# Two-layer graph attention and a graph convolution on one core: row preparation placed between the units of the first attention's first block, x loaded first, the norm's scaling moved to GpSimd

## The chip, the cores and the metric

The kernel runs on one core of a Trainium2 chip. The metric is the device time in microseconds (us), the median of several executions. Engines are named as in the profile: PE is TensorE, DVE is VectorE, ACT is ScalarE, POOL is GpSimd, SP is SyncE. SPq, ACTq and POOLq are the parts of an engine that issue DMAs.

## What is computed

x has 4096 rows of 128 numbers, adj is a 4096 x 4096 matrix of zeros and ones. Cut to what matters:

```python
def gat_layer(h, adj, W, b):
    att = h @ h.T / sqrt(128)
    A = softmax(where(adj > 0, att, NEG), axis=1) * 0.5
    A = A.at[d, d].add(0.5)
    nf1 = sum(adj[:, 0] != 0)          # the first nf1 rows attend to themselves alone
    A = where((d < nf1)[:, None], 0.0, A); A = A.at[d, d].set(where(d < nf1, 1.0, A[d, d]))
    return relu(A @ (h @ W.T + b))

h = relu(layernorm(x))
x = x + gat_layer(gat_layer(h, adj, W0, b0), adj, W1, b1)
h = relu(layernorm(x))
a_hat = adj + eye; dinv = sum(a_hat, axis=1) ** -0.5
x = x + ((a_hat * dinv[:, None] * dinv[None, :]) @ h) @ Wg.T + bg
```

## The kernel before, in words

All engines run programs written out by hand, each in a fixed order, with semaphores between them. Rows are taken in 32 tiles of 128 and in 8 groups of 4 tiles (512 rows). The numbers of h are held transposed, as a sum of two parts (`high`, `low`), so that a product takes three matmuls (`product3`, lines 853 to 855).

**Preparation.** Four DMAs on ACT's queue (line 371) load x, 8 tiles each; behind them on the same queue come the three weights (line 374) and the biases (line 376). For each quarter of x, DVE makes mean and variance (lines 506, 510, 514), ACT takes the root (line 390, a Sqrt), and DVE makes the reciprocal and scales the 8 tiles into `h_in` (lines 520, 523). PE turns a group of `h_in` into a PSUM bank (line 861), ACT writes its relu to `high` (line 394), and DVE the rest to `low` (line 530). From these PE makes the features of the first layer, 12 matmuls for a group (`make_feat`), and DVE adds the bias and stores them in `feat` (line 537). One column of adj is counted to find the rows that attend (lines 570 to 583; one small matmul, line 903). PE begins the attention only when all 8 groups of `low` and `feat` are ready.

**First attention.** 8 blocks of 512 query rows, each with 16 units of 256 key rows. A unit is: six matmuls for the scores (128x512), one exponential on ACT (line 445), one multiplication with the mask on DVE (line 727), and `mix`, 8 matmuls in the source that show as 16 in the trace, into `pAcc` (line 926). PE issues the scores of unit g+1 ahead of the mix of unit g. Behind the exponential of each unit ACT makes one `cast_adj` (line 384, with an accumulator read). POOL adds the groups of `feat` up (`total_feat`, line 335, into `mixed`), PE sums them over the partitions at unit 8 (`sum_feat`, line 882), and DVE makes `tiny_row` from that at unit 10.

**The adjacency.** adj arrives in 128 pieces of 128 x 1024 (`load_adj`, line 247, three buffers). ACT casts a piece to bytes into one of two `nat` buffers (line 384), and SP issues a transposing DMA into `adjT` (`turn_adj`, line 256). SP's order is strict: turn k, then load k+3. A cast k waits for the landing of turn k-2. The multiplication of unit 4n waits for pieces 4n to 4n+3. Before the attention six pieces (`LEAD`) are cast.

After the first attention come the second attention (the same units, no casts), and the convolution (lines 805, 1001, 1002), which the change doesn't touch.

Of the kernel before, what the change touches and what calls it, by code (L numbers as in the profile page):

```python
# [5 lines left out]
ALU = mybir.AluOpType  # L6
ACT = mybir.ActivationFunctionType
# [16 lines left out]
def build(nc, x, adj, W0, b0, W1, b1, Wg, bg, out):  # L24
# [25 lines left out]
    with ExitStack() as ctx:  # L50
# [49 lines left out]
        square, _, _ = place("square", [P, RT, P], F32, offset=lowT_at)  # L100
        W1T_high, _, o = place("W1T_high", [P, P], F32R, offset=o)
# [11 lines left out]
        feat_total = mixed  # L113
# [22 lines left out]
        x_std, _, o = place("x_std", [P, NJ], F32, offset=o)  # L136
# [23 lines left out]
        x_loaded, w_loaded, bias_loaded, col0_loaded = each("x_loaded", 4), sem("w_loaded"), sem("bias_loaded"), sem("col0_loaded")  # L160
        zeroed, consts_ready, node_ready = sem("zeroed"), sem("consts_ready"), sem("node_ready")
        x_stats_made, x_means_made, x_var_ready = sem("x_stats_made"), sem("x_means_made"), sem("x_var_ready")
        x_std_ready, x_rstd_ready, h_ready = sem("x_std_ready"), sem("x_rstd_ready"), sem("h_ready")
# [29 lines left out]
        LN = 4  # L193
        LT = NJ // LN
# [17 lines left out]
        def feat_bank(L, grp):  # L212
            return pAcc[:, grp % 2, :] if L == 0 else group_bank(grp)
# [4 lines left out]
        def adj_tile(b, t):  # L218
            return adj_unit(b, t // 2)[:, t % 2, :]

# [21 lines left out]
        def _(sp):  # L242
# [71 lines left out]
        def _(pool):  # L314
# [8 lines left out]
            nc.gpsimd.memset(feat[:, :, E:W], 1.0).then_inc(feat_ones, 1)  # L323
            pool.wait_ge(feat_ones, 1)
            pool.wait_ge(consts_ready, 3)

            def total_feat(L):
                pool.wait_ge(feat_ready[L], GROUPS)
                if L == 1:
                    pool.wait_ge(epi_step[0], NB * EPI[0])  # L330
                    pool.wait_ge(h1_turned, NB)
                for grp in range(1, GROUPS):
                    wait(pool, feat_totalled[L], grp - 1)
                    before = feat[:, 0:RT, :] if grp == 1 else feat_total[:, :, :]
                    nc.gpsimd.tensor_tensor(feat_total[:, :, :], before, feat[:, RT * grp:RT * (grp + 1), :], ALU.add)\  # L335
                        .then_inc(feat_totalled[L], 1)
# [20 lines left out]
            total_feat(1)  # L357
# [11 lines left out]
        def _(act):  # L369
            for k in range(LN):  # L370
                act.dma_start(x_in[:, LT * k:LT * (k + 1), :].rearrange("p (m a) d -> p m (a d)", a=2),
                              x_rows[:, LT // 2 * k:LT // 2 * (k + 1), :]).then_inc(x_loaded[k], 16)
            for k, w in enumerate((W0, W1, Wg)):
                act.dma_start(w_in[:, k, :], w).then_inc(w_loaded, 16)  # L374
            for row, b in ((bias0, b0), (bias1, b1)):
                act.dma_start(row[:, :], b.rearrange("(a d) -> a d", a=1).broadcast_to([P, P])).then_inc(bias_loaded, 16)
# [10 lines left out]
            def x_root(k):  # L387
                act.wait_ge(x_var_ready, k + 1)
                tiles = slice(LT * k, LT * (k + 1))
                nc.scalar.activation(x_std[:, tiles], x_var[:, tiles], ACT.Sqrt).then_inc(x_std_ready, 1)  # L390

            def high_of_x(grp):
                act.wait_ge(h_turned, grp + 1)
                nc.scalar.activation(high[:, grp * BW:(grp + 1) * BW], group_bank(grp), ACT.Relu).then_inc(high_ready, 1)

            cast_adj(0)
            x_root(0)
# [4 lines left out]
            x_root(1)  # L402
            cast_adj(1)
            high_of_x(0)
            high_of_x(1)
            x_root(2)
            high_of_x(2)
            high_of_x(3)
            x_root(3)
            cast_adj(2)  # L410
            high_of_x(4)
            high_of_x(5)
            cast_adj(3)
            high_of_x(6)
            high_of_x(7)
            for k in range(4, LEAD):
                cast_adj(k)

            def keep_acc(L, b):
# [6 lines left out]
                if b == 0:  # L426
                    act.wait_ge(tiny_ready[L], 1)
# [11 lines left out]
            def attention(L):  # L439
                for b in range(NB):  # L440
                    for u in range(UNITS):
# [7 lines left out]
                        if L == 0 and g + LEAD < LOADS:  # L449
                            cast_adj(g + LEAD)  # L450
# [3 lines left out]
            act.wait_ge(bias_loaded, 32)  # L454
# [46 lines left out]
        def _(dve):  # L501
            def x_variances(k):
                tiles = range(LT * k, LT * (k + 1))
                dve.wait_ge(x_loaded[k], 16)
# [3 lines left out]
                dve.wait_ge(x_stats_made, k + 1)  # L508
# [3 lines left out]
                dve.wait_ge(x_means_made, k + 1)  # L512
# [3 lines left out]
            def x_normal(k):  # L516
                tiles = range(LT * k, LT * (k + 1))
                sl = slice(tiles[0], tiles[-1] + 1)
                dve.wait_ge(x_std_ready, k + 1)
                nc.vector.reciprocal(x_rstd[:, sl], x_std[:, sl]).then_inc(x_rstd_ready, 1)  # L520
                dve.wait_ge(x_rstd_ready, k + 1)
                for t in tiles:
                    last = nc.vector.tensor_scalar(h_in[:, t, :], x_in[:, t, :], x_mv[:, t, 0:1], x_rstd[:, t:t + 1],  # L523
# [508 lines left out]
```

## Time and profile before

| what | us |
|---|---|
| median of 3 runs | 1043.73 (1043.66 to 1049.9) |
| the profiled execution's own time | 1044.5 |
| its span, first to last instruction | 1042.7 |
| PE busy | 999.7 (96%) |
| DVE busy / ACT busy / POOL busy | 520.0 / 500.9 / 52.2 |

Times in the views run from the start of the span. PE's busy share of 96% is an average over stages. The first 47 us are a stage of their own: the preparation, in which PE was busy for about half of the time.

### The profile page before, as it was taken

Reading aid. Unit: us, or ns where it says so; the run is one execution under the profiler, and the core shown is the slowest. Engines: PE = TensorE matmul, PEld = TensorE weight load, DVE = VectorE, ACT = ScalarE, POOL = GpSimd, SP = SyncE. Lnnn points to the kernel's source line nnn. Section 1 sums busy time; section 2 is a strip of 40 time slices with the busy share of each in tenths; the row PEclk is TensorE's granted clock in tenths of the full one; section 3 lists DMA queues with packets and bytes.
Section 4 is the critical chain, followed back from the end, with each engine's and each line's share of the span. In section 5 each row is a group of like instructions: output and inputs, shape, how many; then the busy total and the mean of one; then the engine's idle time right before and its main releaser. Section 6 shows DMA issues by size and latency. Waiting matters only on the chain.

```text
span 1042.7 us, 15596 instructions
## 1 busy us (share of the span) xinstructions
PE 999.7 (96%) x6486; PEld 899.4 (86%) x6486; DVE 520.0 (50%) x887; ACT 500.9 (48%) x690; POOL 52.2 (5%) x42
## 2 busy tenths in 40 slices
PE   2899999999999999999999999999999999789998
PEld 2789999999999999988999999999999999558886
DVE  5643535353545454543445455555555454674443
ACT  3366666666666666621333333333333333346665
POOL 1120000000000000004200000000000000040000
PEclk9999999999999999996999999999999999899999
DMA  7378788998888888740000000000000000200000
GB/s 205 101 197 197 208 227 206 220 209 221 208 220 219 214 216 210 188 146 14 1 1 11 11 11 11 11 12 11 14 15 14 11 11 12 93 14 11 21 21 21
DMA packets 100876, 103.21 MB, mean 99 GB/s; under 512 B 72768, under 2 KB 79680, under 8 KB 100672
## 3 DMA queue, kind: packets, MB, share of 16 engines
q1 hardware_dynamic: 97888, 99.71, 36.9%
q10 hardware_dynamic: 2832, 2.43, 0.8%
q8 instruction: 53, 0.87, 0.4%
q14 instruction: 23, 0.19, 0.1%
q0 software_dynamic: 80, 0.02, 0.0%
HBM read 77.48 MB, written 7.86 MB: 82 GB/s over the span
## 4 chain that ended last, share of the span: by engine, by line
PE 92%; DVE 5%; DMA 1%; ACTq 1%; ACT 1%; issue 1%; SPq 0%; DVEq 0%
PE pAcc L926 43%; PE pS L855 12%; PE pS L853 12%; PE pS L854 12%; PE pAcc L1001 5%; PE pAcc L1002 5%; DVE adj_wide L805 1%; PE pMisc L985 1%; DMA w_in<-in_L_gnn_W_dram 1%; DVE h_in L523 1%; DVE prob L727 1%; ACTq L374 1%; DMA low<-loT_scratch 1%; ACT prob L445 0%; PE pTurn L936 0%
## 5 line engine op out<-in xcount | busy, mean ns | idle before, releaser
L727 DVE TENSOR_TENSOR prob<-prob,adjT 128x1024 f32<-128x1024 f32 x256 | 315.5, 1232 | 424.7 <-ACT prob L445 424.0
L926 PEld LDWEIGHTS pAcc<-feat,prob 128*128 128x128 f32 x4096 | 495.9, 192 | 25.8 <-DVE prob L727 5.5
L926 PE MATMUL pAcc<-feat,prob 128*128 128x129 f32 x4096 | 499.3, 275 | 3.8 <-DVE prob L727 3.6
L445 ACT ACTIVATE prob<-pS 128x1024 f32<-128x1024 f32 x256 | 261.9, 1023 | 416.5 <-PE pS L855 416.5
L853 PE MATMUL pS<-high 128*128 128x512 f32 x512 | 223.6, 437 | 2.7 <-issue 2.0
L855 PE MATMUL pS<-high,low 128*128 128x512 f32 x512 | 203.8, 398 | 0.0
L854 PE MATMUL pS<-low,high 128*128 128x512 f32 x512 | 200.4, 391 | 0.0
L384 ACT ACTIVATE nat<-chunk 128x1024 uint8<-128x1024 f32 x128 | 134.4, 1050 | 2.4 <-DMA adjT<-nat 2.2
L855 PEld LDWEIGHTS pS<-high,low 128*128 128x128 f32 x512 | 96.6, 189 | 22.2
L1001 PE MATMUL pAcc<-adj_wide,z_high 128*128 128x512 f32 x256 | 105.5, 412 | 9.1 <-DVE adj_wide L805 6.5
L853 PEld LDWEIGHTS pS<-high 128*128 128x128 f32 x512 | 97.7, 191 | 14.2 <-issue 3.2
L854 PEld LDWEIGHTS pS<-low,high 128*128 128x128 f32 x512 | 97.9, 191 | 12.0
L1002 PE MATMUL pAcc<-adj_wide,z_low 128*128 128x512 f32 x256 | 103.0, 402 | 0.0
L479 ACT ACTIVATE adj_wide<-adjT 128x512 fp32r<-128x512 uint8 x120 | 75.1, 631 | 54.3 <-PE pAcc L1002 54.3
L805 DVE CAST adj_wide<-adjT 128x512 fp32r<-128x512 uint8 x136 | 65.4, 490 | 58.8 <-PE pAcc L1002 56.0
L1001 PEld LDWEIGHTS pAcc<-adj_wide,z_high 128*128 128x128 f32 x256 | 49.2, 192 | 27.3 <-DVE adj_wide L805 12.8
L1002 PEld LDWEIGHTS pAcc<-adj_wide,z_low 128*128 128x128 f32 x256 | 49.4, 193 | 10.4
L341 POOL TENSOR_TENSOR rstd<-var_eps,minus_half 128x4 f32<-128x4 f32 x8 | 8.3, 1035 | 395.8 <-DVE var_eps L657 395.8
L356 POOL TENSOR_TENSOR dinv<-deg,minus_half 128x32 f32<-128x32 f32 x1 | 5.5, 5463 | 423.9 <-DVE deg L757 423.9
L384 ACT ACTIVATION_READ_ACCUMULATOR nat<-chunk 128x1 f32 x128 | 24.7, 193 | 0.0
L335 POOL TENSOR_TENSOR mixed<-mixed,feat 128x516 f32<-128x516 f32 x12 | 20.8, 1737 | 0.9
L610 DVE SCALAR_TENSOR_TENSOR mixed<-mixed,share,feat 128x128 f32<-128x128 f32 x64 | 18.2, 348 | 0.1
(92 smaller groups left out, 359.1 us busy)
## 6 DMA issues: line engine op xcount, KB each, us to landing
chunk<-in_adj_dram SPq DMA_DIRECT2D x128, 512.0 KB, 4.3
x_in<-in_x_dram ACTq DMA_DIRECT2D x4, 512.0 KB, 11.8
adjT<-nat SPq DMA_TRANSPOSE x128, 3.2
x_block<-in_x_dram SPq DMA_DIRECT2D x8, 256.0 KB, 2.8
x_scratch<-x_block SPq DMA_DIRECT2D x8, 256.0 KB, 2.0
x<-x_scratch SPq DMA_DIRECT2D x1, 2048.0 KB, 7.8
out_dram<-res SPq DMA_DIRECT2D x8, 256.0 KB, 2.1
hiT_scratch<-highT SPq DMA_DIRECT2D x7, 256.0 KB, 5.0
```

The costliest lines, as they stand in the source:

```text
L335: nc.gpsimd.tensor_tensor(feat_total[:, :, :], before, feat[:, RT * grp:RT * (grp + 1), :], ALU.add)\
L384: nc.scalar.activation(nat[:, k % NATS, :], chunk[:, k % CHUNKS, :], ACT.Copy, accum_out=deg_part[:, t, c:c + 1]).then_inc(cast_done, 1)
L445: nc.scalar.activation(prob[:, u % 2, :, :], pS[:, u % 2, :, :], ACT.Exp, scale=SCALE).then_inc(exp_ready[L], 1)
L479: nc.scalar.activation(adj_wide[:, t % SLOTS, :], adj_tile(b, t), ACT.Copy).then_inc(wide_by_act, 1)
L727: nc.vector.tensor_tensor(pr, pr, adj_unit(b, u), ALU.mult).then_inc(prob_ready[L], 1)
L805: nc.vector.tensor_copy(adj_wide[:, t % SLOTS, :], adj_tile(b, t)).then_inc(wide_by_dve, 1)
L853: nc.tensor.matmul(dst, a_high, b_high, start=True, stop=False)
L854: nc.tensor.matmul(dst, a_high, b_low, start=False, stop=False)
L855: return nc.tensor.matmul(dst, a_low, b_high, start=False, stop=True)
L926: mm = nc.tensor.matmul(pAcc[:, t // 2, (t % 2) * W:(t % 2 + 1) * W], prob[:, buf, h, t * P:(t + 1) * P], feat[:, 2 * u + h, :], start=(fi ...
L1001: nc.tensor.matmul(pAcc[:, b % 2, :], z_high[:, t, :], adj_wide[:, t % SLOTS, :], start=(t == 0), stop=False)
L1002: nc.tensor.matmul(pAcc[:, b % 2, :], z_low[:, t, :], adj_wide[:, t % SLOTS, :], start=False, stop=(t == NJ - 1)).then_inc(adj_used, 1)
```

## The change

It does the following.

- x is loaded by SP, in 8 DMAs of one group each (`load_rows`). The first stands ahead of all pieces of adj, the second behind piece 0, two more behind piece 2, then the biases; each of the other four follows a `turn_adj` and `load_adj`. ACT's queue keeps only the weights.
- DVE makes the variances by groups of 4 tiles. POOL takes the power -0.5 and scales the 4 tiles into `h_in` (`x_normal`). ACT's Sqrt, DVE's reciprocal and DVE's scaling go.
- Turning goes through the single bank `pTurn`, and the first features through `pMisc`, since `pS` and `pAcc` are in use by the attention.
- PE starts the attention after two groups are turned. `prepare_at(u)` on PE and DVE, and a line in ACT's loop, put the other groups between the units of block 0: turning of group u/2+2 in even units, features of group (u+1)/2 in odd units.
- ACT casts 4 pieces ahead of the attention, then two behind each of the first two exponentials, then one for each unit.
- The count of rows moves to units 12 and 14, `sum_feat` to unit 15. `feat_total` lies in `lowT`'s place and no longer in `mixed`, and has 512 columns in place of 516.

The diff, cut to its core:

```diff
         def feat_bank(L, grp):
-            return pAcc[:, grp % 2, :] if L == 0 else group_bank(grp)
+            return pMisc[:, :] if L == 0 else group_bank(grp)
+        def casts_before(g):
+
+            return min(4 + g + min(g, LEAD - 4), LOADS)
...
-            for k in range(CHUNKS):
-                load_adj(k)
+            load_rows(0)
+            load_adj(0)
+            load_rows(1)
+            load_adj(1)
+            load_adj(2)
+            load_rows(2)
+            load_rows(3)
+            for row, b in ((bias0, b0), (bias1, b1)):
+                sp.dma_start(row[:, :], b.rearrange("(a d) -> a d", a=1).broadcast_to([P, P])).then_inc(bias_loaded, 16)
             for k in range(LOADS):
                 turn_adj(k)
                 if k + CHUNKS < LOADS:
                     load_adj(k + CHUNKS)
+                if k + 4 < GROUPS:
+                    load_rows(k + 4)
...
+            def x_normal(grp):
+                tiles = slice(RT * grp, RT * (grp + 1))
+                pool.wait_ge(x_var_ready, grp + 1)
+                nc.gpsimd.tensor_tensor(x_rstd[:, tiles], x_var[:, tiles], minus_half[:, tiles], ALU.pow).then_inc(x_rstd_ready, 1)
+                pool.wait_ge(x_rstd_ready, grp + 1)
+                for t in range(RT * grp, RT * (grp + 1)):
+                    last = nc.gpsimd.tensor_scalar(h_in[:, t, :], x_in[:, t, :], x_mv[:, t, 0:1], x_rstd[:, t:t + 1],
+                                                   ALU.subtract, ALU.mult)
+                last.then_inc(h_ready, 1)
...
-            total_feat(0)
+            for grp in range(4):
+                x_normal(grp)
+            for grp in range(1, GROUPS):
+                pool.wait_ge(feat_ready[0], grp + 1)
+                add_total(0, grp)
+                if grp + 3 < GROUPS:
+                    x_normal(grp + 3)
...
+                        if L == 0 and b == 0 and u % 2 == 1 and u // 2 + 2 < GROUPS:
+                            high_of_x(u // 2 + 2)
+                        if L == 0:
+                            for k in range(casts_before(g), casts_before(g + 1)):
+                                cast_adj(k)
...
+            def prepare_at(u):
+
+                if u % 2 == 0 and u // 2 + 3 < GROUPS:
+                    x_variances(u // 2 + 3)
+                if u % 2 == 1 and u // 2 + 2 < GROUPS:
+                    low_of_x(u // 2 + 2)
+                if u % 2 == 1 and u // 2 + 1 < GROUPS:
+                    keep_feat(0, u // 2 + 1)
...
             def turn_h(grp):
-                pe.wait_ge(h_ready, grp // 2 + 1)
-                wait(pe, low_ready, grp - 3)
+                pe.wait_ge(h_ready, grp + 1)
+                wait(pe, low_ready, grp)
...
             def scores(L, g):
                 wait(pe, exp_ready[L], g - 1)
+                if L == 0 and g < UNITS and g % 2 == 0:
+                    pe.wait_ge(low_ready, g // 2 + 1)
...
+                if L == 0 and b == 0 and u % 2 == 0:
+                    pe.wait_ge(feat_ready[0], u // 2 + 1)
...
+            def prepare_at(u):
+
+                if u % 2 == 0 and u // 2 + 2 < GROUPS:
+                    turn_h(u // 2 + 2)
+                if u % 2 == 1 and u // 2 + 1 < GROUPS:
+                    make_feat(0, u // 2 + 1)
```

On PE, where the attention starts, before: the small matmul of the row count (L903), then the scores of units 0 and 1 and the first mix.

```order
L855 MATMUL pAcc<-W0T_high,low 128x128
L903 MATMUL pMisc<-col_sum,ones 128x1 [waits col0_counted]
L853 MATMUL pS<-high 128x512 [waits feat_ready0,low_ready]
L854 MATMUL pS<-low,high 128x512
L855 MATMUL pS<-high,low 128x512
```

The same place of the changed kernel, from the features of group 1, which stand in unit 1 (L855 to L857 are its `product3`, L918 its mix), to the turning of group 3 (L863):

```order
L857 MATMUL pMisc<-W0T_high,low 128x128
L918 MATMUL pAcc<-feat,prob 128x129 [waits prob_ready0]
L918 MATMUL pAcc<-feat,prob 128x129 x7
L855 MATMUL pS<-high 128x512 [waits exp_ready0]
L856 MATMUL pS<-low,high 128x512
L857 MATMUL pS<-high,low 128x512
L855 MATMUL pS<-high 128x512
L856 MATMUL pS<-low,high 128x512
L857 MATMUL pS<-high,low 128x512
L863 MATMUL pTurn<-ident,h_in 128x128 [waits low_ready,h_ready]
L863 MATMUL pTurn<-ident,h_in 128x128 x3
L918 MATMUL pAcc<-feat,prob 128x129 [waits feat_ready0,prob_ready0]
```

Before, all features stood ahead of the first scores. Now the turning and the features stand between scores and mixes.

On ACT, the start before (L384 casts a piece of adj, L394 makes `high`, L390 is the root, L445 the exponential):

```order
L384 ACTIVATE nat,deg_part<-chunk 128x1024 [waits mask_landed0,chunk_loaded2]
L394 ACTIVATE high<-pS 128x512 [waits h_turned] x2
L384 ACTIVATE nat,deg_part<-chunk 128x1024 [waits mask_landed1,chunk_loaded0]
L394 ACTIVATE high<-pS 128x512 [waits h_turned] x2
L384 ACTIVATE nat,deg_part<-chunk 128x1024 [waits mask_landed2,chunk_loaded1]
L384 ACTIVATE nat,deg_part<-chunk 128x1024 [waits mask_landed3,chunk_loaded2]
L445 ACT_TABLE_LOAD [waits scores_ready0]
L445 ACTIVATE prob<-pS 128x1024 [waits bias_loaded]
```

and in the changed kernel (L408 casts, L413 makes `high`, L450 is the exponential):

```order
L408 ACTIVATE nat,deg_part<-chunk 128x1024 [waits chunk_loaded0]
L413 ACTIVATE high<-pTurn 128x512 [waits h_turned]
L408 ACTIVATE nat,deg_part<-chunk 128x1024 [waits chunk_loaded1]
L413 ACTIVATE high<-pTurn 128x512 [waits h_turned]
L408 ACTIVATE nat,deg_part<-chunk 128x1024 [waits mask_landed0,chunk_loaded2]
L408 ACTIVATE nat,deg_part<-chunk 128x1024 [waits mask_landed1,chunk_loaded0]
L450 ACTIVATE prob<-pS 128x1024 [waits scores_ready0]
L408 ACTIVATE nat,deg_part<-chunk 128x1024 [waits mask_landed2,chunk_loaded1]
L408 ACTIVATE nat,deg_part<-chunk 128x1024 [waits mask_landed3,chunk_loaded2]
L450 ACTIVATE prob<-pS 128x1024 [waits scores_ready0]
```

The first exponential has moved ahead of casts 4 and 5, and the table load in front of it is gone, as is the one for the root; one load stands at ACT's start.

## Rows read from the trace of the kernel before

**Rows 1.** By stretch: PE, PEld, DVE, ACT, POOL busy; PEclk, DMA share, GB/s.

```profile
0.00:47.37 47.37, 25.13 (x133) 23.56 (x134) 30.01 (x127) 14.56 (x29) 3.11 (x11) 1.00 0.60 158
103.30:460.00 356.70, 356.11 (x2477) 326.89 (x2476) 168.15 (x189) 230.98 (x337) 0.00 (x0) 1.00 0.82 205
```

**Rows 2.** Chain that ended last, 0 to 104 us: start, duration, what.

```profile
3.22 5.20 ACTq L374
...
9.03 7.36 DMA w_in<-in_L_gnn_W_dram
...
24.63 2.14 DVE h_in L523 x8
...
33.87 0.21 PE pAcc L854
...
42.14 0.11 PE pAcc L853
...
50.35 1.03 ACT prob L445
...
52.78 2.05 PE pAcc L926 x16
...
56.23 1.78 PE pAcc L926 x16
...
101.54 1.78 PE pAcc L926 x16
```

**Rows 3.** The same chain at 120 us: a block's turning at full pace.

```profile
120.59 0.44 PE pTurn L936 x4
```

**Rows 4.** Groups of DVE and ACT instructions: busy us, mean ns, idle before.

```profile
L506 DVE BATCH_NORM_STATS2 x_stats<-x_in 128x6 f32<-128x128 f32 x32 | 6.6, 280 | 10.1 <-DMA x_in<-in_x_dram 10.1
L530 DVE SCALAR_TENSOR_TENSOR low<-pS,high 128x512 fp32r<-128x512 f32 x8 | 5.2, 685 | 1.0 <-ACT high L394 1.0
L384 ACT ACTIVATE nat<-chunk 128x1024 uint8<-128x1024 f32 x128 | 134.4, 1050 | 2.4 <-DMA adjT<-nat 2.2 <-issue 0.2
```

**Rows 5.** Groups of POOL instructions.

```profile
L335 POOL TENSOR_TENSOR mixed<-mixed,feat 128x516 f32<-128x516 f32 x12 | 20.8, 1737 | 0.9
L341 POOL TENSOR_TENSOR rstd<-var_eps,minus_half 128x4 f32<-128x4 f32 x8 | 8.3, 1035 | 395.8 <-DVE var_eps L657 395.8
L318 POOL TENSOR_SCALAR_AFFINE_SELECT ident<-ident 128x128 f32<-128x128 f32 x1 | 0.3, 293 | 0.1
```

**Rows 6.** DMA issues, 0 to 60 us: size, median us from issue to landing; then adjT's landings.

```profile
w_in<-in_L_gnn_W_dram ACTq DMA_DIRECT2D x3, 64.0 KB, 7.4
adjT<-nat SPq DMA_TRANSPOSE x9, 3.0
DMA to landing us min/median/max: 2.4/3.0/4.0
```

**Rows 7.** DMA issues of the whole page: the load of one group of x.

```profile
x_block<-in_x_dram SPq DMA_DIRECT2D x8, 256.0 KB, 2.8
```

**Rows 8.** Landings of the transposing DMAs, 60 to 460 us.

```profile
DMA to landing us min/median/max: 2.4/3.2/6.5
```

**Rows 9.** Timeline at the start and in block 0: start, duration, idle before in brackets.

```profile
0.75 1.35 SPq L247 DMA_DIRECT2D chunk<-in_adj_dram  x3
...
49.05 1.28 ACT L445 ACT_TABLE_LOAD   x1 [5.84 <-PE pS L855]
...
53.35 1.60 DVE L727 TENSOR_TENSOR prob<-prob,adjT 128x1024 f32<-128x1024 f32 x1 [0.62 <-ACT prob L445]
...
60.50 1.23 DVE L727 TENSOR_TENSOR prob<-prob,adjT 128x1024 f32<-128x1024 f32 x1 [1.95 <-ACT prob L445]
...
65.79 1.02 ACT L445 ACTIVATE prob<-pS 128x1024 f32<-128x1024 f32 x1 [1.11 <-PE pS L855]
```

**Rows 10.** By stretch, columns as rows 1: DMA at the start, PE in the preparation.

```profile
4.00:6.00 2.00, 0.00 (x0) 0.00 (x0) 0.00 (x0) 0.00 (x0) 0.00 (x0) 1.00 1.07 381
...
25.00:30.00 5.00, 5.00 (x25) 5.00 (x25) 4.93 (x26) 0.77 (x2) 0.00 (x0) 1.00 0.00 0
```

More of the change, by code:

```diff
@@ L323, in _, with add_total @@
             nc.gpsimd.memset(feat[:, :, E:W], 1.0).then_inc(feat_ones, 1)
+            nc.gpsimd.memset(tiny_row[:, E:W], N * TINY).then_inc(consts_ready, 1)
             pool.wait_ge(feat_ones, 1)
[L325 to L336, printed above, removed]
+            pool.wait_ge(consts_ready, 4)
+            def x_normal(grp):
[7 more added lines that the diff above has]
+                last.then_inc(h_ready, 1)
+            def add_total(L, grp):
+                wait(pool, feat_totalled[L], grp - 1)
+                before = feat[:, 0:RT, 0:E] if grp == 1 else feat_total[:, :, :]
+                nc.gpsimd.tensor_tensor(feat_total[:, :, :], before, feat[:, RT * grp:RT * (grp + 1), 0:E], ALU.add)\
+                    .then_inc(feat_totalled[L], 1)
             def root_x1(b):
@@ L385, in cast_adj @@
                                      accum_out=deg_part[:, t, c:c + 1]).then_inc(cast_done, 1)
[L387 to L390, printed above, removed]
             def high_of_x(grp):
                 act.wait_ge(h_turned, grp + 1)
-                nc.scalar.activation(high[:, grp * BW:(grp + 1) * BW], group_bank(grp), ACT.Relu).then_inc(high_ready, 1)
-            cast_adj(0)
-            x_root(0)
+                nc.scalar.activation(high[:, grp * BW:(grp + 1) * BW], pTurn[:, :], ACT.Relu).then_inc(high_ready, 1)
             act.wait_ge(w_turned, 3)
@@ L501, in _, with x_variances @@
         def _(dve):
-            def x_variances(k):
-                tiles = range(LT * k, LT * (k + 1))
-                dve.wait_ge(x_loaded[k], 16)
+            def x_variances(grp):
+                tiles = range(RT * grp, RT * (grp + 1))
+                dve.wait_ge(x_loaded[grp], 16)
                 for t in tiles:
@@ L511, in x_variances @@
                 last.then_inc(x_means_made, 1)
-                dve.wait_ge(x_means_made, k + 1)
+                dve.wait_ge(x_means_made, grp + 1)
                 sl = slice(tiles[0], tiles[-1] + 1)
                 nc.vector.tensor_scalar(x_var[:, sl], x_mv[:, sl, 1], EPS_LN, None, ALU.add).then_inc(x_var_ready, 1)
[L516 to L523, printed above, removed]
-                                                   ALU.subtract, ALU.mult)
-                last.then_inc(h_ready, 1)
             def low_of_x(grp):
@@ L937, in turn_h1 @@
                 mm.then_inc(h1_turned, 1)
+            def prepare_at(u):
[3 more added lines that the diff above has]
+                    make_feat(0, u // 2 + 1)
+                if u == 14:
+                    pe.wait_ge(col0_counted, 1)
+                    pe.wait_ge(feat_ready[0], GROUPS)
+                    nc.tensor.matmul(pMisc[:, 3 * P:3 * P + 1], ones[:, :], col0_sum[:, :], start=True, stop=True)\
+                        .then_inc(col0_total, 1)
+                if u == 15:
+                    sum_feat(0)
             def attention(L):
                 scores(L, 0)
+                if L == 0:
+                    pe.wait_ge(w_low_ready, 2)
+                    make_feat(0, 0)
                 for b in range(NB):
```

139 lines of the change are left out of this document (53 added, 86 removed).

## The prediction

> **What bounds the kernel now.** I read the use of the engines by stretch first. From 103.3 to 460 us PE is busy for 356.11 of 356.70 us; in the preparation, 0 to 47.37 us, for 25.13 of 47.37 [rows 1]. So the attention runs at PE's pace and the preparation doesn't. The chain of waits then shows what the first 53 us go to: ACT's queue blocked in the issue of a weight behind the loads of x (5.20 us), the weight's landing (7.36), then DVE scaling rows and PE making features in turn, up to the first mix at 52.78 [rows 2]. From there each unit takes 59.40 - 56.23 = 3.17 us (the mix of 1.78 us and six score matmuls of 0.23); mix 15 starts at 101.54 [rows 2], so block 0 ends at 103.32. In these units ACT idles 1.11 us and DVE 1.95 us [rows 9]. Two things are worth little in the preparation and a lot in block 0: idle ACT and DVE time that can take the row work, against PE time that costs its full length. The change buys an earlier first mix and pays for it with PE work put into a stage where PE has no gap.
>
> **A: when the first mix starts.** Two chains lead to it, and the later decides.
>
> The chain of scores: the first issue on SP is at 0.75 [rows 9]; a group of x lands 2.8 us behind its issue [rows 7], beside the weights, so at about 4.0. DVE's statistics for 4 tiles (4 x 0.28, less overlap, and the short steps behind) take 1.5: 5.5. POOL's power takes 1.04 [rows 5]: 6.5. The scaling of a 128x128 tile on POOL isn't in this trace. From below: 0.29 us, the affine select of the same shape with one input; from above: 1.74 us, an addition of 516 columns with two inputs [rows 5]. I take 0.45, near the first, since shape and number of inputs are its. So 1.8 for four tiles, rows of group 0 ready at 8.4, those of group 1 at 8.4 + 1.04 + 1.8 = 11.2. PE turns group 1 (4 x 0.21 and a hand-off): 12.3. From here PE works without a pause, at the pace of the first 40 us, where a matmul of 128 columns takes 0.21 us; that falls to 0.11 only at 42 us [rows 2]. Scores of unit 0, six at twice 0.23, 2.7; features of group 0, 12 x 0.21 = 2.6; scores of unit 1, 2.7; turning of group 2, 0.9: together 8.9, so PE is free for the mix at 21.2.
>
> The chain of masks: unit 0 needs pieces 0 to 3 landed. The weights land at about 6 (issued from 0.75 on with nothing ahead; the range is 2.8 to the 7.4 us that they took behind x [rows 6, 7]), PE and ACT turn and copy them by 7.6, cast 0 (1.05 + 0.19 [rows 4]) ends at 8.8, `high` of group 0 at 10.0, cast 1 at 11.3. Its turning DMA lands 3.0 us after the issue [rows 6], or 4.2 if the issue's own 1.2 us comes on top: 14.3 to 15.5. Cast 3 waits for it and ends 1.25 later, its own turn lands at 18.6 to 21.0, and the multiplication adds 1.23 [rows 9]: 19.8 to 22.2. The bytes allow it: four groups of x, the first pieces, weights and biases are some 3.3 MB, about 9 us at 381 GB/s [rows 10].
>
> I take 21.5 for the first mix, against 52.78 [rows 2]: **-31.3 us**. Ends: 19.5 (a tile at 0.29, both landings at 2.4) and 28.5 (two landings in series at the 6.5 of the longest [rows 8]).
>
> The three table loads before (1.28 each, the last ahead of the first exponential [rows 9]) become one, at ACT's start, beside the wait for the weights: that is inside the 21.5.
>
> **B: what PE does more behind the first mix.** Turning of groups 3 to 7, 5 x 0.44 [rows 3] = 2.2. Features of groups 1 to 7: 7 x 12 x 0.11 [rows 2] = 9.3. The count's matmul, 0.3. `sum_feat` moves from unit 8 to 15 and costs the same. Sum **+11.8 us**. Nothing hides it, PE has no gap there.
>
> **C: the clock.** The PEclk column says 1.00 in the preparation, but the spacing of 0.21 us against 0.11 shows 1.2 GHz before 42 us and 2.4 GHz after. PE ran without a pause from 25 to 30 us and stayed slow [rows 10]. In the new kernel it starts its unbroken work at 12.3; if the pace rises before the first mix this costs nothing more, if units 0 and 1 still run slow, up to 3.5 (half of their 7 us of PE work). I take **+1.5**.
>
> **D: hand-offs.** DVE gets per pair of units 1.5 (statistics) + 0.69 (`low` [rows 4]) + as much for the features, a pass over 512 columns too, 2.9 us into 2 x 1.95 us of idle time [rows 9]: it fits. ACT gets 0.6 per pair into 2.2 us; in units 0 and 1 it gets one cast more each, 2.5 us, and there cast 4 and 5 wait for landings ahead of the second exponential; PE has scores, features and a mix to do meanwhile. POOL needs 1.04 + 1.8 for a group and 1.74 for a sum, 4.6 us in the 8 us of two units. SP's queue: four more loads of x, each between a load and the next turn, about 0.5 us of issue each [rows 9] in units 0 to 3, where the casts are two units ahead. I take **+1.0** for all, 0 to 4.
>
> One step looks wrong at first: scaling on GpSimd. Its additions made one multiplication of DVE 1.60 us long instead of 1.23 [rows 9]; that fits in DVE's 1.95 us of idle time. The Trainium skill (GPSIMD Engine Reference, section "When to use GPSIMD") advises VectorE for elementwise work, but calls one-input operations on GpSimd roughly line-rate; its best case of 1.8 cycles an element would make a tile some 0.2 us without its fixed cost, an estimate from that page, and the first mix would then come up to 2 us sooner. Here no run shows it.
>
> **Sum.** -31.3 + 11.8 + 1.5 + 1.0 = -17.0. Behind block 0 all is as before. The profiled execution took 1044.5, so 1027.5; the median of the runs stands 0.8 below it, so 1026.7, **1027 us**. Its own ends: 1044.5 - 33.3 + 11.8 = 1023, and 1044.5 - 24.3 + 11.8 + 3.5 + 4 = 1039.5.
>
> **Rivals.**
> 1. *Late masks.* Turns queue behind loads of x and adj on the same queue, and both landings in the chain take 6.5 instead of 3 [rows 8]: +7, so 1034. For it: the DMA engines are full until about 12 us. Against: turns in the start of the old kernel landed within 4.0 [rows 6], though with fewer loads ahead. 12 in 100.
> 2. *One bank for turning, one for features.* The round trip PE, ACT, DVE comes late and PE waits in each of seven pairs by 1.2 us: +8.4, 1036. Against: `low` of a group is done two units before its bank is asked for, and features have a mix, the scores and a turning (3.6 us) for 1.4 us of DVE. 9 in 100.
> 3. *GpSimd as the bound.* With c us a tile the rows of group 7 are ready at 5.5 + 8 x 1.04 + 32c + 4 x 1.74 = 20.8 + 32c, and 21 us of PE work follow. Forecast end of block 0 is 86.3, so POOL binds from c = 1.4; at c = 1.74 the end is 97.5, 6 us before the old 103.3, so 1038.5; at 1.9 the gain is gone. 4 in 100.
> 4. *Slower: the clock doesn't rise in block 0.* If short waits at the many new hand-offs keep PE at 1.2 GHz, its work in block 0 (50.5 + 11.8 = 62.3 us) doubles: 1027.5 + 62.3 - 1.5 = 1088. It eats the gain from 17 us of work done slow. For it: the preparation stayed slow for over 20 us although PE was half busy. Against: there PE was idle for 22 of 47 us [rows 1]; with the waits of C and D it is idle here for a few of 65. The Trainium skill (TensorE: Matmul & The Clock Gate, section "HAM oscillation — how this bites in real kernels") describes such a kernel, slow after every wait for a load; by that rule the time is this rival's. The trace agrees only for the preparation. 4 in 100.
>
> The forecast itself has 71 in 100.
>
> **How the numbers follow.** What a measurement tells from no change is about 1% (10.4 us), so faster means below 1033.3. Forecast 0.71, of rivals 1 and 2 about half (0.10): faster 0.81. The rest of them and rival 3: same 0.15. Rival 4: slower 0.04. The range runs from just under the lower end of the sum, 1021.5, to 1037, which takes in rivals 1 and 2.
>
> **What would show it.** Right: the first mix at 20 to 23 us; scores, features and mixes without gaps from unit 2 on; pairs of units of about 8.1 us; the first scores of block 1 near 86 us; a POOL tile under 0.6 us; the rest of the trace shifted as a whole. Wrong: PE waiting for `feat`, `low` or `h_in` in block 0, matmuls of 0.21 us beyond unit 2, DVE waiting for adjT at units 0 or 4, or ACT for a landing ahead of an exponential.

## The result, and the profile after

| | before | after |
|---|---|---|
| median, us | 1044.07 (1043.66 to 1049.9, 4 runs) | 1029.85 (1022.72 to 1034.02, 4 runs) |
| ratio, with its 95% interval | | 0.9845 (0.9808 to 0.9882) |
| the profiled execution's own time / span | 1044.5 / 1042.7 | 1028.79 / 1027.0 |

The changed kernel is faster by 1.2 to 1.9%. The forecast was 1027, with a range of 1021.5 to 1037. In the profiled executions the difference of the spans is 15.7 us. The first view to read is again the chain of waits, here of the changed kernel: start, duration, what.

```profile
6.96 3.15 POOL h_in L348 x4
...
12.97 4.50 DMA adjT<-nat
...
19.55 4.25 DMA adjT<-nat
...
24.02 1.23 DVE prob L727
...
25.29 3.69 PE pAcc L918 x16
...
31.66 1.84 PE pAcc L918 x16
...
87.45 1.79 PE pAcc L918 x16
...
439.57 1.79 PE pAcc L918 x16
...
474.22 2.05 PE pAcc L918 x16
```

This answers to [rows 2]. The first mix starts at 25.29 instead of 52.78, and two landings of transposed pieces of adj stand in the chain where the weight, DVE's scaling and the features stood. Mix 15 starts at 87.45 instead of 101.54. Before, the last mix shown of the first attention and the first of the second stand at:

```profile
453.71 1.79 PE pAcc L926 x16
489.56 2.05 PE pAcc L926 x16
```

The account, by these places (us):

| stretch | before | after | difference |
|---|---|---|---|
| start to first mix | 52.78 | 25.29 | -27.5 |
| first mix to end of mix 15 | 50.54 | 63.95 | +13.4 |
| then to the last mix shown of attention 1 | 350.4 | 350.3 | -0.1 |
| from there to the first mix of attention 2 | 35.85 | 34.65 | -1.2 |
| the rest | 553.1 | 552.8 | -0.3 |

By stretch (PE, PEld, DVE, ACT, POOL busy, then PEclk, DMA share, GB/s), to hold against [rows 1]:

```profile
0.00:25.29 25.29, 9.10 (x39) 7.21 (x39) 7.95 (x34) 10.82 (x20) 15.60 (x27) 1.00 0.94 261
25.29:35.31 10.02, 10.02 (x62) 9.46 (x63) 6.17 (x22) 6.01 (x10) 7.58 (x7) 0.83 1.01 233
35.31:86.80 51.49, 51.49 (x381) 47.96 (x380) 28.47 (x57) 29.04 (x45) 32.73 (x26) 1.00 0.70 175
```

From the first mix on PE has no gap at all: 10.02 of 10.02 and 51.49 of 51.49 us. In the start the DMA engines (share 0.94) and POOL (15.6 of 25.3 us busy) are now the busiest.

The 27.5 us hang on which execution of the kernel before is taken. Its start has a quick and a slow course with the same code (shown below, where the passage between the attentions is filled): in its profile the first mix comes at 52.78, in another at 58.11. In five profiles, of the changed kernel and of edits that leave its first mix in place, that mix starts between 25.20 and 25.80. Against the slow course the start would have gained 32.8 us.

### The profile page after: what moved, and what is told of

Same layout as the page of the kernel before. It is cut to its first block, busy times and chain, and to the rows that moved or that the text cites. A ratio compares the mean times of both kernels' runs of the same rounds, so it can differ in the third digit from the quotient of the medians.

```text
span 1027.0 us, 15627 instructions
## 1 busy us (share of the span) xinstructions
PE 991.8 (97%) x6486; PEld 892.4 (87%) x6486; DVE 510.8 (50%) x855; ACT 497.8 (48%) x684; POOL 92.5 (9%) x83
## 4 chain that ended last, share of the span: by engine, by line
PE 93%; DVE 3%; DMA 2%; ACT 1%; POOL 0%; issue 0%; SPq 0%; DVEq 0%; POOLq 0%; ACTq 0%
PE pAcc L918 44%; PE pS L857 12%; PE pS L855 12%; PE pS L856 12%; PE pAcc L1012 5%; PE pAcc L1013 5%; DVE adj_wide L807 1%; DMA adjT<-nat 1%; PE pMisc L996 1%; DMA low<-loT_scratch 1%; PE pTurn L928 0%; DVE prob L727 0%; DMA x_in<-in_x_dram 0%; PE pTurn L863 0%; PE pMisc L857 0%
## 5 line engine op out<-in xcount | busy, mean ns | idle before, releaser
L918 PEld LDWEIGHTS pAcc<-feat,prob 128*128 128x128 f32 x4096 | 496.6, 192 | 26.0 <-DVE prob L727 6.6
L918 PE MATMUL pAcc<-feat,prob 128*128 128x129 f32 x4096 | 501.2, 275 | 5.6 <-DVE prob L727 5.6
L450 ACT ACTIVATE prob<-pS 128x1024 f32<-128x1024 f32 x256 | 262.1, 1024 | 422.8 <-PE pS L857 422.8
L855 PE MATMUL pS<-high 128*128 128x512 f32 x512 | 223.9, 437 | 2.0 <-issue 2.0
L857 PE MATMUL pS<-high,low 128*128 128x512 f32 x512 | 203.9, 398 | 0.0
L408 ACT ACTIVATE nat<-chunk 128x1024 uint8<-128x1024 f32 x128 | 134.4, 1050 | 7.3 <-DMA adjT<-nat 7.3
L857 PEld LDWEIGHTS pS<-high,low 128*128 128x128 f32 x512 | 96.7, 189 | 22.3
L855 PEld LDWEIGHTS pS<-high 128*128 128x128 f32 x512 | 97.8, 191 | 13.5 <-issue 2.4
L348 POOL TENSOR_SCALAR h_in<-x_in,x_mv,x_rstd 128x128 f32<-128x128 f32 x32 | 28.9, 913 | 0.8
L408 ACT ACTIVATION_READ_ACCUMULATOR nat<-chunk 128x1 f32 x128 | 24.7, 193 | 0.0
L355 POOL TENSOR_TENSOR feat_total<-feat_total,feat 128x512 f32<-128x512 f32 x12 | 22.5, 1877 | 13.6 <-DVE feat L533 13.1
```

The costliest lines, as they stand in the source:

```text
L348: last = nc.gpsimd.tensor_scalar(h_in[:, t, :], x_in[:, t, :], x_mv[:, t, 0:1], x_rstd[:, t:t + 1], ALU.subtract, ALU.mult)
L408: nc.scalar.activation(nat[:, k % NATS, :], chunk[:, k % CHUNKS, :], ACT.Copy, accum_out=deg_part[:, t, c:c + 1]).then_inc(cast_done, 1)
L450: nc.scalar.activation(prob[:, u % 2, :, :], pS[:, u % 2, :, :], ACT.Exp, scale=SCALE).then_inc(exp_ready[L], 1)
L855: nc.tensor.matmul(dst, a_high, b_high, start=True, stop=False)
L857: return nc.tensor.matmul(dst, a_low, b_high, start=False, stop=True)
L918: mm = nc.tensor.matmul(pAcc[:, t // 2, (t % 2) * W:(t % 2 + 1) * W], prob[:, buf, h, t * P:(t + 1) * P], feat[:, 2 * u + h, :], start=(fi ...
```

## The experiments

All are edits of the changed kernel unless said otherwise. Single executions of one kernel lie up to 14 us apart for a reason shown further down, so an edit of the start is judged by where the first mix and mix 15 stand in its profile, and the medians are given beside that. Each such place is that of one execution; where the start's code is that of the changed kernel (the kernel with the passage filled) a second profile has them at 25.36 and 87.45, within 0.1 us.

**POOL's tiles on DVE.**

```diff
-                    last = nc.gpsimd.tensor_scalar(h_in[:, t, :], x_in[:, t, :], x_mv[:, t, 0:1], x_rstd[:, t:t + 1],
+                    last = nc.vector.tensor_scalar(h_in[:, t, :], x_in[:, t, :], x_mv[:, t, 0:1], x_rstd[:, t:t + 1],
```

> The changed kernel with the 4 tiles of each group scaled on DVE instead of POOL (POOL keeps the power). Theory: the 3.15 us that POOL takes for four tiles delayed both chains to the first mix, since cast 1 on ACT stands behind the first `high`, which waits for these tiles. With DVE's 1.2 us the first `high` is ready near 9.3 us instead of 11.3, cast 1 ends 2 us sooner, and the first mix moves from 25.3 to about 23.3 us; median about 2 us under the changed kernel's 1029.9. Rival, the DMA engines set the landings: the first mix stays at 25.3 and the time too. Second rival, DVE gets too full in block 0: end of block 0 (89.2 us) moves later by more than 1 us.

Chain of waits of this kernel:

```profile
17.96 4.13 DMA adjT<-nat
...
23.59 2.77 PE pAcc L925 x16
```

The first mix is at 23.59, 1.7 us sooner, and mix 15 at 85.72; median 1023.97, ratio to before 0.9815 (0.9758 to 0.9873). The first theory holds with 1.7 of its 2.0 us; the end of block 0 doesn't move later, so DVE's extra work does no harm there.

**Cast 1 ahead of the first `high`.**

```diff
             cast_adj(0)
-            high_of_x(0)
             cast_adj(1)
+            high_of_x(0)
```

> The changed kernel with cast 1 on ACT ahead of the first `high` and nothing else. Theory: the chain of masks is cast 1, its turn's landing, cast 3, its turn's landing. Cast 1 runs at 8.4 instead of 11.8 us, its turn goes out at about 10.9 (behind a load of adj and one of x on SP) instead of 12.97, and the first mix comes at about 23.3 instead of 25.3 us. Rival, the chain of scores through POOL's tiles decides: cast 1 is no help, first mix at 25.3. Rival, the DMA engines decide: the landing gets longer by what the issue is earlier.

```profile
11.27 3.15 POOL h_in L348 x4
...
19.62 4.22 DMA adjT<-nat
...
25.34 0.80 PE pAcc L918 x2
```

A miss: the first mix stays at 25.34; median 1026.71, ratio 0.9841 (0.9783 to 0.9899). Turn 1 did go out a microsecond sooner (11.88 instead of 12.97), but cast 2 stands behind the second `high`, which waits for POOL's second four tiles. Turn 2 then starts at 17.27, SP issues a load of adj and one of x behind it, and turn 3 follows at 19.62. So the chain of masks went through POOL's tiles twice over, by cast 1 and by cast 2, and taking away one of the two ways moved nothing at the first mix. Mix 15 even came 1.2 us later:

```profile
88.61 1.79 PE pAcc L918 x16
```

In this execution the granted clock stayed at 0.50 until 31 us, in that of the changed kernel until 28.6; the edit is not shown to be the cause.

**Both**, the two edits above in one kernel.

> Both: tiles scaled on DVE and cast 1 ahead of the first `high`. Theory: cast 1 is then no longer behind POOL's tiles, so the two edits hardly add up: first mix at about 23.3 us as with either alone, with PE done with scores, features and turning by 19 us and waiting longer for the masks. Rival, two separate delays that add up: first mix near 21.3 us.

```profile
10.92 5.60 DMA adjT<-nat
...
17.78 4.10 DMA adjT<-nat
...
23.38 3.01 PE pAcc L925 x16
```

First mix at 23.38, mix 15 at 85.53, 1.9 us ahead of the changed kernel; the two hardly add up, as expected, since DVE scaling alone has mix 15 at 85.72. In the chain two landings and the casts are left ahead of the first product. All four runs lie within 2.2 us: median 1021.21 (1019.58 to 1021.73), ratio 0.9777 (0.9731 to 0.9823). It is the lowest median of all, but most of its distance to the others isn't the edits' doing, as the passage below shows.

**PE kept busy ahead of the first mix.**

```diff
+                        if L == 0 and g == 0:
+                            for k in range(10):
+                                nc.tensor.matmul(pAcc[:, 0, :], high[:, 0:P], high[:, 0:BW], start=True, stop=True)
```

> The changed kernel with ten extra 128x512 matmuls on PE between the turning of group 2 and the first mix, whose result nobody reads. Theory: PE stood idle for 3.8 us ahead of the first mix, the granted clock fell to 0.50 as it began, and the mix took 3.69 us instead of 1.84. With the gap filled the first mix starts at the same 25.3 us but takes about 1.9 us, and block 0 ends 1.9 us sooner (87.4 instead of 89.2 us). Rival, the clock has nothing to do with the gap: the first mix takes 3.7 us again and the end doesn't move or moves later.

The changed kernel by microsecond around its first mix (columns as above; the one before the DMA share is the granted clock):

```profile
25.00:26.00 1.00, 0.71 (x3) 0.71 (x4) 1.00 (x5) 1.00 (x3) 0.00 (x0) 0.68 1.53 282
26.00:27.00 1.00, 1.00 (x7) 1.00 (x6) 0.93 (x7) 0.43 (x1) 0.27 (x1) 0.50 0.91 189
...
29.00:30.00 1.00, 1.00 (x6) 0.78 (x6) 0.00 (x0) 0.79 (x1) 1.00 (x2) 1.00 0.90 303
```

and the chain with the filler:

```profile
25.20 2.05 PE pAcc L918 x16
...
29.90 1.84 PE pAcc L918 x16
...
85.69 1.79 PE pAcc L918 x16
```

PE had waited 3.8 us for DVE, the clock fell to 1.2 GHz as the mix began, and the mix took 3.69 us. With the gap filled it starts at the same time, takes 2.05, and mix 15 comes 1.8 us sooner. The theory holds. The median doesn't show it: 1028.41, from single runs of 1019.92 to 1031.55, ratio 0.9854 (0.9805 to 0.9904).

**Feature matmuls of block 0 issued twice.**

```diff
-                for t in range(4):
+                for t in list(range(4)) * (2 if L == 0 and grp > 0 else 1):
```

> The changed kernel with each group's 12 feature matmuls in block 0 issued twice (groups 1 to 7; the result is the same). Theory: PE has no gap in block 0 from unit 2 on, so the 84 extra matmuls cost their full 84 x 0.11 = 9.3 us, and block 0, from first mix to the end of mix 15, takes 73.2 instead of 63.9 us. Rival: part of the preparation is hidden beside waits for ACT, DVE or POOL; then the block grows by less than 7 us.

```profile
25.80 3.59 PE pAcc L918 x16
...
97.26 1.79 PE pAcc L918 x16
```

From 25.80 to 99.05 are 73.25 us against 63.95: +9.3, to the tenth what 84 matmuls of 0.11 cost. PE work moved into block 0 is paid in full (a single run: 1038.43).

**Each tile scaled twice on POOL**, the first time into a spare place.

```diff
+                for t in range(RT * grp, RT * (grp + 1)):
+                    nc.gpsimd.tensor_scalar(extra[:, t, :], x_in[:, t, :], x_mv[:, t, 0:1], x_rstd[:, t:t + 1],
+                                            ALU.subtract, ALU.mult)
```

> The changed kernel with every tile scaled twice on POOL, once into a spare place. A tile then costs 1.56 us alone and about 2.0 beside DVE. Theory: the first mix comes about 6 us later (two groups' tiles lie ahead of the second `high`), and a pair of units can't be shorter than POOL's 1.04 + 8.1 + 2.1 = 11.3 us against 8.11 us now, so block 0 grows by 3 us for each of some 5 pairs, 12 to 16 us. Rival, POOL is well covered: only the first mix moves.

PE's waits for POOL in this kernel, from 25 to 100 us (engine, tile, releaser: sum in us, times, longest), and its chain:

```profile
PE pTurn L867 <- POOL h_in L352: 7.8, 5, 1.8
```

```profile
102.42 1.79 PE pAcc L922 x16
```

The first mix starts at 31.41, 6.1 us later as expected, and mix 15 at 102.42, 15.0 later. So block 0 grew by 8.9 us and not by the 12 to 16 of the theory: the five waits for POOL's rows are there, but they take 7.8 us together, 1.6 each and not 3. The third rival of the prediction is a real mechanism: it begins somewhere between 0.8 to 1.0 us a tile, where PE never waits, and twice that, where all the gain is gone (a single run: 1045.54).

**The order of loads alone, in the kernel before.** SP issues the four loads of x between the first pieces of adj, as in the change; ACT's queue has the weights only.

```diff
-            for k in range(CHUNKS):
-                load_adj(k)
+            load_rows(0)
+            load_adj(0)
+            load_rows(1)
+            load_adj(1)
+            load_adj(2)
+            load_rows(2)
+            load_rows(3)
```

> The kernel before with the order of the loads alone changed: x in four DMAs and the biases on SP as in the changed kernel, ACT's queue with the weights only. Theory: the weights land near 6 us instead of 16.4 and DVE starts on the rows sooner, but DVE's own 30 us of work and the hand-offs with PE and ACT stay, so the first mix moves from 52.78 to 45 to 48 us and the kernel gets 5 to 8 us faster, less than half of the change's gain. Rival, the loads were the whole start-up: the first mix moves by the full 10 us or more. Rival, nothing: DVE was the bound from the first row on.

```profile
46.65 0.21 PE pAcc L860
46.86 0.23 PE pAcc L861
...
54.66 2.05 PE pAcc L932 x16
```

In the medians nothing is seen: 1045.34, ratio 0.9996 (0.9965 to 1.0028), in ten runs. The first theory is wrong, and so is the reason given for the rival. DVE did start sooner: the features of groups 2 and 3 began at 29.86 instead of 33.42. But PE's features ran at 0.21 us a matmul to their end at 47 us, where in the profile of before the spacing fell to 0.11 at 42 us [rows 2]. That isn't this edit's doing: the kernel before with only its passage filled, two experiments further down, has the old order of loads and the slow features too, with its first mix at 58.11. Against that execution, of like pace, the order of loads alone brings 3.5 us at the features, at the first mix and at mix 15 (103.42 against 106.87). So it is worth 3.5 us of the start at most, which ten runs don't tell from nothing.

**The old order of loads in the changed kernel.** x, weights and biases on ACT's queue, adj alone on SP.

```diff
-                if k + 4 < GROUPS:
-                    load_rows(k + 4)
...
+            for grp in range(GROUPS):
+                act.dma_start(x_in[:, RT * grp:RT * (grp + 1), :].rearrange("p (m a) d -> p m (a d)", a=2),
+                              x_rows[:, RT // 2 * grp:RT // 2 * (grp + 1), :]).then_inc(x_loaded[grp], 16)
```

> The changed kernel with the loads as they were: all of x and then the weights and biases on ACT's queue, pieces of adj alone on SP. Theory: the weights land near 16 us; ACT's copies of them stand ahead of cast 0, so the chain of masks starts 9 to 10 us later and the first mix comes at 33 to 36 us instead of 25.3; the median rises by 8 to 11 us, to about 1039. Rival, the chain of scores through POOL decides and the loads hardly matter: first mix under 29 us.

```profile
10.53 6.05 DMA w_in<-in_L_gnn_W_dram
...
31.91 3.81 PE pAcc L910 x16
...
95.31 1.79 PE pAcc L910 x16
```

First mix 31.91, mix 15 at 95.31, 7.9 us later than with x first: the theory's chain (weights, ACT's copies, cast 0), with 6.6 instead of 8 us at the first mix. The median doesn't follow: 1031.71, ratio 0.9872 (0.9822 to 0.9922), 1.9 us above the changed kernel and not 8 to 11. Its runs too are of two kinds, 1028.35 and 1028.68 at a mean granted clock of 0.993 and 0.990, and 1034.74 and 1039.32 at 0.985 and 0.980. By the places in the traces the order of loads is worth 7.9 us of the start once PE no longer waits for all rows, and at most 3.5 without that; interleaving under the old order brings mix 15 from 101.54 to 95.31, 6.2 us (11.6 against the slow course of 106.87).

**The passage between the attentions filled.** Behind the first attention PE waits for reloaded rows.

```diff
             attention(0)
+            for k in range(8):
+                nc.tensor.matmul(pMisc[:, 0:P], ones[:, :], WgT[:, :], start=True, stop=True)
             pe.wait_ge(exp_ready[0], NB * UNITS)
```

> The changed kernel with eight extra 128x128 matmuls (about 1.8 us, result not read) on PE behind the last mix of the first attention, where PE waits for the reloaded rows. Theory: the executions of the changed kernel lie 8 us apart because in some of them the granted clock falls to 0.50 behind that wait (452 to 472 us in its profile) and in others it doesn't; with the wait filled the clock stays up, the passage from the last mix of the first attention to the first of the second takes about 26.5 instead of 34.65 us, and all runs lie near 1022. Rival: the clock falls for another reason, and the runs are spread over 1022 to 1032 as before.

> The same eight matmuls in the kernel before. Theory: before too pays the slow passage (35.85 us in its profile) in most executions, so it gets about 8 us faster, near 1036, and the changed kernel with the same filler stays 15 to 16 us under it. Rival: only the changed kernel reacts, and then part of its measured gain was luck of the passage.

In the changed kernel: first mix of attention 2 at 467.58 instead of 474.22 in its profile, but the four runs lie between 1022.12 and 1028.85 (mean granted clock 0.994 for the first and 0.985 for the last); median 1026.67, ratio 0.9837 (0.979 to 0.9884). In the kernel before: no gain, 1044.21, ratio 1.001 (0.9983 to 1.0037), ten runs. Its profile has the shorter passage (29.33 us with the filler in it, instead of 35.85), but the first mix came at 58.11 instead of 52.78, in a start that the edit doesn't touch: the features (here one of their last matmuls) stayed at 0.21 us a matmul to their end there too.

```profile
50.10 0.21 PE pAcc L854
...
58.11 2.05 PE pAcc L926 x16
...
106.87 1.78 PE pAcc L926 x16
```

Both theories fall in part. The clock does go with the passage, but eight matmuls don't hold it in every execution, and the start of the kernel before has the same kind of luck.

**All together.** DVE scaling, both casts early, casts 2 and 3 into two spare buffers, the last four loads of x behind turns 4 to 7, the filler ahead of the first mix; then the same with the passage filled. Beside the edits shown above:

```diff
+        def nat_of(k):
+            return spare[:, k - 2, :] if k in (2, 3) else nat[:, k % NATS, :]
...
-                if k + 4 < GROUPS:
-                    load_rows(k + 4)
+                if 4 <= k < GROUPS:
+                    load_rows(k)
```

> The changed kernel with all that the earlier runs pointed to: tiles scaled on DVE, casts 0 and 1 ahead of the first `high`, casts 2 and 3 into two spare byte buffers (no wait for a landing), the last four loads of x behind turns 4 to 7, and the ten filling matmuls ahead of the first mix. Theory: turns 0 to 3 go out about every 1.9 us from 8.5 us on, the fourth lands at 18 to 19, the first mix starts at about 20.5 us against 23.4 with the two edits together, and takes 2.05 us: end of block 0 near 84 us, 5 us under the changed kernel; median near 1019. Rival, the DMA engines are full by then and the fourth mask lands no sooner than 21: first mix at 22.5 or later.

> The same with the eight filling matmuls behind the first attention's last mix. Theory from the run with that filler alone, whose executions stayed 6 us apart: the filler doesn't hold the clock in every execution, so the spread of single runs stays at 6 to 10 us and the median is that of the run without it, within 3 us. Rival: with both fillers the clock stays up and all runs lie within 2 us, near 1016.

Chain of the first of the two (L971 is the filler) and its line of DVE's timeline:

```profile
21.05 2.32 PE pAcc L971 x10
23.37 1.79 PE pAcc L930 x16
...
83.65 1.79 PE pAcc L930 x16
```

```profile
20.90 1.22 DVE L739 TENSOR_TENSOR prob<-prob,adjT 128x1024 f32<-128x1024 f32 x1 [2.27 <-DMA adjT<-spare]
```

The fourth mask lands at 20.8, not at 18 to 19 (the rival had it at 21 or later), and the first product is ready at 22.1; by then PE is still in the filler, for another 1.2 us, since its scores ran at 0.43 us a matmul to 20 us. In the profile of the second kernel, with the same start, the scores run at 0.23 from 17.6 us on and the first mix starts at 22.10. Mix 15 is at 83.65 in the first, 3.8 us ahead of the changed kernel, and at 83.16 in the second, the earliest of all. Its passage, with the eight matmuls in it, is the slow one all the same, 35.27 us:

```profile
83.16 1.79 PE pAcc L930 x16
...
435.28 1.79 PE pAcc L930 x16
...
470.55 2.16 PE pAcc L930 x16
```

Yet the medians are 1026.7 (ratio 0.9835, 0.979 to 0.9881) and 1026.13 (0.9817, 0.9777 to 0.9856), 5 us above the simpler version with both edits. By their mean granted clock these two kernels had the slow passage in nearly every run (0.981 to 0.985 in nine of ten; the tenth, at 0.991, took 1019.24), that one never (0.990 to 0.992 in four of four).

**The passage, in two profiles.** Columns as above. The changed kernel:

```profile
451.00:455.00 4.00, 4.00 (x26) 4.00 (x25) 3.93 (x8) 0.60 (x1) 0.00 (x0) 0.63 0.99 373
455.00:460.00 5.00, 5.00 (x25) 5.00 (x25) 1.82 (x4) 0.00 (x0) 0.00 (x0) 0.50 0.04 15
```

and the kernel with the filler ahead of the first mix, whose code is the same here:

```profile
451.00:455.00 4.00, 4.00 (x39) 4.00 (x38) 3.78 (x8) 0.60 (x1) 0.00 (x0) 1.00 0.55 206
455.00:460.00 5.00, 2.89 (x26) 2.64 (x25) 2.78 (x7) 0.00 (x0) 0.65 (x1) 1.00 0.05 7
```

The same matmuls run in both. In the first the granted clock falls to 0.50 (1.2 GHz), and the way from the last mix shown of the first attention to the first of the second takes 34.65 us; in the other it stays at 1.00 (2.4 GHz) and that way takes 26.22. That is 8.4 us, most of the 11.3 between the single runs of the changed kernel: the one of 1022.72 has a mean granted clock of 0.993, the others (1028.79, 1030.91, 1034.02) have 0.980 to 0.984. Only profiled executions show the passage itself; for the others it is inferred from the mean clock. The profiled executions of before and after both took the slow passage (35.85 and 34.65 us), and that of before had the quick start, so the 15.7 us between them is the smaller of the two differences that its start allows; against a start like that of 58.11 it would be 21. What decides which passage an execution takes stays open: it came and went between runs of one kernel, and a longer filler there wasn't tried.

## Why the prediction was right, point by point

The forecast ratio was 1027 to 1043.73; measured is 0.9845 (0.9808 to 0.9882), and 1029.85 is 2.9 us above the forecast. In the profiled executions the change gave 15.7 us of the 17.0. The mechanism was right; that the sum comes within 1.3 us is in part luck, since 3.8 us missed in A stand against 0.9 less than forecast in B to D and 1.6 behind block 0 that weren't forecast. The place A starts from, 52.78, was the quick one of two as well, which the prediction couldn't know from one trace.

- **A, the first mix: -31.3 forecast, -27.5 measured.** The chain of masks did decide, and the end lies within the bounds given (19.5 to 28.5), but 3.8 us late. Two sizes and the chain itself were off. The tile on POOL takes 0.78 us, not 0.45, so four take 3.14:

```profile
11.20 3.14 POOL L348 TENSOR_SCALAR h_in<-x_in,x_mv,x_rstd 128x128 f32<-128x128 f32 x4
```

  Cast 1, put at 11.3, ended just ahead of its turn's issue at 12.97, behind the `high` that waits for these tiles; the kernel with the tiles on DVE got 1.7 us back. The landings in the chain took 4.50 and 4.25 us, where I had 3.0 to 4.2: the first rival in a small form. And the chain has one member more than the forecast gave it: turn 3 follows turn 2 and two loads in SP's queue, and turn 2 waits for cast 2. Cast 3 was done at 18.71, and its turn went out at 19.55, behind these two:

```profile
18.71 0.32 SPq L248
19.07 0.43 SPq L268
```

  The cast alone moved up brought nothing for that reason. The other chain, that of scores, came out at 21.5 where 21.2 was forecast, and that was luck: it began 3.1 us late for POOL's tiles, and PE's spacing fell to 0.11 us a matmul at 18.6 us, where the forecast had it slow to the end.
- **B, PE's added work: +11.8 forecast, right.** Block 0 from its first mix to the end of mix 15 grew by 13.4; B, C and D together were 14.3. With the filler ahead of the first mix, which takes C out, it grew by 11.7 (25.20 to 87.48, against 50.54 before). The features issued twice gave +9.3, the price forecast for one set.
- **C, the clock: +1.5 forecast, +1.7 measured** (block 0 takes 63.95 us without the filler, 62.28 with it), but by another course, so the size is luck. I expected PE to come into its first units still slow from the start. In the trace its pace had risen at 18.6 us, and the clock fell again at the end of the wait of 3.8 us ahead of the first mix. The Trainium skill (TensorE: Matmul & The Clock Gate, section "HAM oscillation — how this bites in real kernels") has slowness after a wait for a load; the trace agrees for this one wait, the only one that PE has in block 0.
- **D, hand-offs: +1.0 forecast, 0 found.** PE is busy for 51.49 of 51.49 us behind unit 1. Pairs of units came every 8.12 us (mix at 35.31, then 43.43), as forecast, and DVE's and POOL's additional work found its place.
- **The rest** was put at nothing and gave 1.6, of which 1.2 in the passage between the attentions. PE runs the same matmuls there, and the granted clock stood at 0.50 for some 20.5 us there after the change and for some 24 before, so this too goes with the clock.

Of the rivals, the first came in part (3.8 us late, of which the landings (8.75 instead of 6.0 to 8.4) have at most 2.8). The second did not come: PE waits for no bank. The third is shown to exist by the tiles scaled twice, and doubling is what it takes to lose the gain. The fourth touched one mix of 64 us of work.

One reason was wrong that cost nothing: DVE's multiplication was to lengthen beside POOL [rows 9]. In block 0 it is POOL that gives way. Four tiles take 4.08 us, while DVE's multiplication, which begins 0.16 us ahead of them, stays at 1.23:

```profile
44.24 4.08 POOL L348 TENSOR_SCALAR h_in<-x_in,x_mv,x_rstd 128x128 f32<-128x128 f32 x4
```

```profile
44.08 1.23 DVE L727 TENSOR_TENSOR prob<-prob,adjT 128x1024 f32<-128x1024 f32 x1 [1.05 <-ACT prob L450]
```

That isn't a rule for the pair. In the kernel with the tiles scaled twice, where POOL works without a pause, a multiplication that begins 0.26 us behind one of POOL's additions takes 2.09, while the addition takes 1.27, not the 2.20 of the same one behind DVE's start in the changed kernel:

```profile
41.78 1.27 POOL L359 TENSOR_TENSOR feat_total<-feat 128x512 f32<-128x512 f32 x1
42.04 2.09 DVE L731 TENSOR_TENSOR prob<-prob,adjT 128x1024 f32<-128x1024 f32 x1 [0.98 <-ACT prob L454]
```

In both pairs the one that began second was lengthened.

The advice of the Trainium skill weighed in the prediction (GPSIMD Engine Reference, section "When to use GPSIMD") was right in its first half and not in its second: scaling on DVE is better by 1.7 us at the first mix, and "roughly line-rate" isn't what 0.78 us for 128 columns looks like, beside some 0.27 us for the same tile on DVE [rows 2: eight in 2.14 us]. The measurement decides.

## What to carry to other kernels

Work put under a busy engine costs its full length there (+9.3 us for 84 matmuls), and still pays when it lets that engine start earlier (-27.5): price both in one sum. An earlier start has to be looked for along every queue that the chain passes, since an in-order engine or an issuing queue hands a delay on from one item to the next; here one cast moved up was worth nothing, and the same order of loads was worth 7.9 us with interleaving and at most 3.5 without. Where the clock makes single runs differ by 8 us, judge an edit of a few us by the positions of its stage in the trace, and take more than one profile of the kernel before: its start has two courses, 5.3 us apart. Scaling on DVE is worth 1.7 us and cast 1 ahead of `high` 0.2 more by these positions; that the two gave the lowest median, 1021.21 (ratio 0.9777), owes most to the quick passage in all four runs, by their clock.

## What the runs showed of the hardware that was not expected

- A one-input operation on POOL took 0.78 us for 128 columns alone and 1.02 beside DVE's multiplications. In the two pairs shown the work that began second was lengthened: four tiles of POOL behind DVE's start took 4.08 instead of 3.14 us, a multiplication of DVE behind the start of a two-input addition of POOL 2.09 instead of 1.23.
- The granted clock fell at the end of one wait of 3.8 us, although PE had worked at full pace for the 3 us before it; the mix behind it took 3.69 us instead of 2.05 with the wait filled.
- The same code between the attentions took 26 us in some executions and 35 in others, with the granted clock at 1.00 in the one and at 0.50 for some 20 us in the other. Ten matmuls ahead of the first mix removed the first kind of loss; eight ahead of the second attention didn't remove this one reliably (28.01 us in one profile, 35.27 in another).
- The start of the kernel before has such luck too: first mix at 52.78 or 58.11 with the same code. In the first 25 us of the changed kernel the PEclk column reads 1.00 throughout, where the scores' spacing of 0.43 us up to 17.9 us, against 0.23 later, shows 1.2 GHz for part of them.
